# Pairs inside groups of eight fields move from the feature layout to the batch layout, with their sums on ScalarE

## The edit

**Who computes what.** Packs are put into four groups of four (eight fields). The 28 pairs inside a group are computed by batch units in the batch layout; the other pairs are 48 full feature units a quarter (`F_UNITS`), in 12 rounds of four. Half units and dense sums are gone.

**A batch unit** (`B_UNITS`: group, tile of 128 samples, part; 16 a quarter) has a pack of `xt` as weights (64 rows x 128 samples) and the pairs' matrices streaming, so products have samples on partitions: part 0 is pack 1 (128 columns) and pack 3 (384) against the group's earlier fields, part 1 is pack 2 (256) and the pairs inside packs (twice 64), each in both halves of the array. It takes a slot of the same `t_ps` ring. VectorE multiplies it in two instructions with the gathered rows in `raw` and writes `prod_a`, a ring of six. ScalarE sums every stretch of 64 columns by one activation that writes its accumulator to a column of `zb` (16 in part 0, 12 in part 1). Two transposes bring a quarter's `zb`, with the dense features in its last 16 columns, to the feature layout (`turn_sums`), and the first layer takes it as its fourth part.

**What follows.** `prep_ps` has two packs (a bank): from quarter 1 on a fill has four transposes and one copy. The sums of rounds 8 to 11 of a quarter are 16 of 256 columns, so z has three tiles. `raw` is a ring of six groups (24 packs); the gathers of a group wait for the batch products of six groups before. The first batch units stand at the head of quarter 0, and in the last quarter two batch units stand in each of the first eight rounds; between, 1 or 2 a round. The last quarter's first layer takes three of its parts before the last sums. Matrices come in the same number of columns.

```diff
-UNITS = [(k, tuple(range(m, min(m + 2, k)))) for k in range(1, PACKS) for m in range(0, k, 2)]
+F_UNITS = [(k, (m, m + 1)) for k in range(GROUP, PACKS) for m in range(0, k // GROUP * GROUP, 2)]
+B_UNITS = [(g, t, part) for g in range(GROUPS) for t in range(BT) for part in range(2)]
+SUMS = (8, 6)
...
+def batch_units(r):
+    q, at = divmod(r, ROUNDS)
+    if q == 0:
+        begin = {0: (0, 4), 2: (4, 6), 3: (6, 8), 6: (8, 10), 7: (10, 12), 11: (12, 16)}.get(at, (0, 0))
+    elif q < QUARTERS - 1:
+        begin = (at * NBU // ROUNDS, (at + 1) * NBU // ROUNDS)
+    else:
+        begin = (min(NBU, 2 * at), min(NBU, 2 * at + 2))
+    return [("B", q, u) for u in range(*begin)]
...
+def sums_after(r):
+    if r < EARLY_ROUNDS:
+        return []
+    if r < ROUNDS:
+        return [(0, u) for u in {10: (), 11: (12, 13)}.get(r, (r + 2,))]
+    own = [(q, u) for kind, q, u in ORDER[r] if kind == "B"]
+    return [(0, 14), (0, 15)] + own if r == ROUNDS else own
...
+                if n >= RING and at == 0:
+                    pool.wait_ge(prod_done, COUNT[("B",) + last_unit(n - RING)])
...
+            def sum_along(q, u):
+                g, t, part = B_UNITS[u]
+                own = nth(q, u) % ARING
+                act.wait_ge(prod_done, COUNT["B", q, u])
+                col = g * GROUP_SUMS + part * 2 * SUMS[0]
+                for n in range(2):
+                    for f in range(SUMS[part]):
+                        cells = prod_a[:, own, n, f * EMBED:(f + 1) * EMBED]
+                        last = nc.scalar.activation(cells, cells, ACT.Copy, accum_out=zb[:, q, t, col:col + 1])
+                        col += 1
+                last.then_inc(reduced, 1)
...
+                if nth(q, u) >= ARING:
+                    dve.wait_ge(reduced, nth(q, u) - ARING + 1)
+                dve.wait_ge(t_done, COUNT["B", q, u])
...
+                def against_first(n, pack, begin):
+                    cols = COL[g, pack]
+                    return nc.tensor.matmul(product[:, n, begin:begin + cols.stop - cols.start],
+                                            xt[n * EMBED:(n + 1) * EMBED, slot_of(q, GROUP * g + pack), t * P:(t + 1) * P],
+                                            k_sb[n * EMBED:(n + 1) * EMBED, cols], start=True, stop=True)
...
+                if part == 0:
+                    for pack, begin in ((1, 0), (3, 2 * EMBED)):
+                        for n in range(2):
+                            last = against_first(n, pack, begin)
+                else:
+                    for n in range(2):
+                        against_first(n, 2, 0)
+                    for c in range(2):
+                        for n in range(2):
+                            last = within(n, c)
...
+            def turn_sums(q):
+                pe.wait_ge(prep_copied, PREP_COUNT["turn", q] - 1)
+                pe.wait_ge(reduced, (q + 1) * NBU)
...
                for t in range(BT):
+                    last = nc.tensor.transpose(prep_ps[:, t * P:(t + 1) * P], zb[:, q, t, :], ident_sb[:])
+                last.then_inc(prep_done, 1)
...
+            def last_layers(q):
+                pe.wait_ge(prep_copied, PREP_COUNT["turn", q])
+                pe.wait_ge(z_copied, 2 * q + 1)
+                for piece in range(2):
+                    take_turn(TURN_OF["piece", q, piece])
+                    for m in (2 * piece, 2 * piece + 1):
+                        for part in (3, 0, 1):
+                            z_part(q, m, part)
+                feature_sums(LAST - 1)
```

More of the change, by code:

```diff
@@ new lines, in order @@
+def order():
+    out = []
+    for r in range(LAST):
+        q, at = divmod(r, ROUNDS)
+        feature = [("F", q, at * BURST + n) for n in range(BURST)]
+        batch = batch_units(r)
+        if q == 0:
+            out.append(batch + feature)
+        else:
+            out.append([x for n in range(BURST) for x in batch[n:n + 1] + feature[n:n + 1]])
+    return out
+ORDER = order()
+COUNT = {unit: n + 1 for n, unit in enumerate(x for units in ORDER for x in units)}
+QUARTER_DONE = [max(COUNT["F", q, NF - 1], COUNT["B", q, NBU - 1]) for q in range(QUARTERS)]
@@ new lines, in newest_pack, with first_round @@
+def newest_pack(unit):
+    kind, q, u = unit
+    return q * PACKS + (F_UNITS[u][0] if kind == "F" else B_UNITS[u][0] * GROUP + GROUP - 1)
+FILLS = [(p,) for p in range(PACKS)] + [(p, p + 1) for p in range(PACKS, QUARTERS * PACKS, 2)]
+FILL_OF = {p: j for j, packs in enumerate(FILLS) for p in packs}
+def first_round(j):
+    return min(r for r, units in enumerate(ORDER) for x in units if newest_pack(x) >= FILLS[j][0])
+FIRST_ROUND = [first_round(j) for j in range(len(FILLS))]
+EARLY_ROUNDS = 2
@@ L89, in piece_count, with turn_after, prep_uses @@
+def turn_after(r):
+    q, at = divmod(r, ROUNDS)
+    if q == QUARTERS - 1 and at == LAST_TURN_ROUND:
+        return q
+    return q - 1 if q and at == TURN_ROUND else None
 def piece_count(q, piece):
     return q * PER_QUARTER + sum(PIECE_BANKS[:piece + 1])
+def prep_uses():
+    out = []
+    for r in range(LAST):
+        if r < EARLY_ROUNDS:
+            out += [("fill", j) for unit in ORDER[r] for j in fills_before(unit)]
+        if turn_after(r) is not None:
+            out.append(("turn", turn_after(r)))
+        out += [("fill", j) for j in before_sums(r + 1) + after_sums(r + 1)]
+    return out
@@ L94, in turns @@
+PREP_COUNT = {use: n + 1 for n, use in enumerate(prep_uses())}
 def turns():
     out = []
[L97 to L101, removed]
+    for r, units in enumerate(ORDER):
+        out += units
+        if piece_after(r):
+            out.append(("piece",) + piece_after(r))
+    return out + [("piece", QUARTERS - 1, piece) for piece in range(PIECES)]
@@ L266, in _ @@
+            for r in range(LAST):
+                for kind, q, u in ORDER[r]:
+                    if kind == "F":
+                        feature_multiply(q, u, r)
+                    else:
+                        batch_multiply(q, u)
         @block.tensor
@@ L339, in layer @@
                 if piece < 2:
[L340 to L345 removed]
+                    for m in (2 * piece, 2 * piece + 1):
+                        for part in (3, 0, 1, 2):
+                            last = z_part(q, m, part)
                         last.then_inc(layer_done, 1)
```

473 lines of the change are left out of this document (275 added, 198 removed).

## The computation

```python
e = jnp.stack([tbl_0[ids[:, 0]], ..., tbl_31[ids[:, 31]]], axis=1)        # 1024 x 32 x 64
iu, ju = jnp.triu_indices(32, k=1)
z = jnp.einsum('bpe,fpe,bpf->bp', e[:, iu, :], kernel, e[:, ju, :])       # 1024 x 496
h = jnp.concatenate([z, dense_ctx], axis=1)                               # 1024 x 512
h = jnp.maximum(h @ W_top1 + b_top1, 0.0)                                 # 512
h = jnp.maximum(h @ W_top2 + b_top2, 0.0)                                 # 256
y = h @ W_top3
```

## Baseline

| what | value |
|---|---|
| median of 3 runs | 471.23 us (471.15 to 472.52) |
| the profiled execution | 471.08 us, its span 469.3 us |
| mean granted TensorE clock | 0.996 |
| 256 gathers | 944 ns each |
| 32 half units' three products on VectorE | 685, 427 and 417 ns |
| DMA | 19.41 MB, mean 41 GB/s |

### One profiled run, no edit

How to read it: one execution, slowest core, us unless ns; L and a number is a source line. 1 busy time by engine, 2 the same in 40 slices (tenths; PEclk the granted TensorE clock), 3 DMA queues, 4 the chain that set the end, 5 groups by cost and what they waited for, 6 DMA issues and landing times.

```text
span 469.3 us, 7916 instructions
## 1 busy us (share of the span) xinstructions
PE 438.2 (93%) x3432; PEld 263.1 (56%) x3432; DVE 305.6 (65%) x320; ACT 42.0 (9%) x101; POOL 241.9 (52%) x260
## 2 busy tenths in 40 slices
PE   0159999999999999999999999999999999999988
PEld 0036556556456765665556674565556765565646
DVE  0045878788774656788777456788787437878850
ACT  1000000100111110000011110000001110000002
POOL 5777777777777777777777777753300000000000
PEclk9998999999999999999999999999999999999999
DMA  4444454511111111111111111110000000000000
GB/s 125 110 114 135 134 168 154 162 28 27 27 27 28 27 27 29 27 26 30 27 30 25 27 29 27 27 22 13 11 3 0 1 1 0 1 1 1 0 1 0
DMA packets 11834, 19.41 MB, mean 41 GB/s; under 512 B 5141, under 2 KB 5785, under 8 KB 11673
## 3 DMA queue, kind: packets, MB, share of 16 engines
q0 software_dynamic: 8192, 8.40, 10.1%
q1 hardware_dynamic: 2592, 8.34, 5.6%
q10 hardware_dynamic: 1016, 2.17, 1.3%
HBM read 18.89 MB, written 0.00 MB: 40 GB/s over the span
## 4 chain that ended last, share of the span: by engine, by line
PE 91%; POOL 5%; issue 2%; DMA 1%; DVE 1%; ACT 0%; DVEq 0%
PE t_ps L289 46%; PE z_ps L321 23%; PE t_ps L343 6%; POOL raw L173 5%; PE prep_ps L307 4%; PE t_ps L295 3%; PE t_ps L352 3%; PE t_ps L290 1%; PE z_ps L324 1%; PE t_ps L358 1%; DVE prod L252 1%; DMA raw<-tbl,ids_sb 1%; PE z_ps L329 1%; DMA ids_sb<-ids 1%; ACT xt L192 0%
## 5 line engine op out<-in xcount | busy, mean ns | idle before, releaser
L252 DVE TENSOR_TENSOR prod<-t_ps,xt 128x1024 f32<-128x1024 f32 x224 | 259.1, 1215 | 93.1 <-PE t_ps L290 93.1
L173 POOL DMA_INDIRECT raw<-tbl,ids_sb x256 | 241.7, 944 | 93.7 <-issue 76.2
L289 PE MATMUL t_ps<-xt,k_sb 64*128 64x256 f32 x960 | 232.4, 390 | 0.0
L290 PE MATMUL t_ps<-xt,k_sb 64*128 64x256 f32 x960 | 232.4, 390 | 0.0
L289 PEld LDWEIGHTS t_ps<-xt,k_sb 64*128 64x128 f32 x960 | 172.3, 188 | 67.7 <-issue 26.6
L290 PEld LDWEIGHTS t_ps<-xt,k_sb 64*128 64x128 f32 x960 | 172.4, 189 | 0.0
L321 PE MATMUL z_ps<-prod,sel_sb 128*32 128x512 f32 x960 | 122.9, 599 | 0.5 <-DVE prod L260 0.5
L321 PEld LDWEIGHTS z_ps<-prod,sel_sb 128*32 128x32 f32 x960 | 26.3, 109 | 54.7 <-issue 46.5
L256 DVE TENSOR_TENSOR prod<-t_ps,xt 128x512 f32<-128x512 f32 x32 | 21.9, 685 | 53.2 <-PE t_ps L297 53.2
L307 PE MATMUL prep_ps<-ident_sb,raw 128*128 128x128 f32 x128 | 28.5, 305 | 27.8 <-DMA raw<-tbl,ids_sb 26.7
L192 ACT ACTIVATE xt<-prep_ps 128x256 f32<-128x256 f32 x64 | 24.5, 382 | 284.6 <-PE prep_ps L307 283.3
(11 more groups left out here) (15 smaller groups left out, 42.0 us busy)
## 6 DMA issues: line engine op xcount, KB each, us to landing
raw<-tbl,ids_sb POOLq DMA_INDIRECT x256, 2.5
w_sb<-w ACTq DMA_DIRECT2D x1, 1024.0 KB
k_sb<-kmat SPq DMA_DIRECT2D x1, 992.0 KB, 5.0
k_sb<-kmat SPq DMA_DIRECT2D x1, 896.0 KB
k_sb<-kmat SPq DMA_DIRECT2D x1, 864.0 KB, 4.5
k_sb<-kmat SPq DMA_DIRECT2D x1, 768.0 KB, 4.2
k_sb<-kmat SPq DMA_DIRECT2D x1, 736.0 KB, 4.0
k_sb<-kmat SPq DMA_DIRECT2D x1, 640.0 KB, 3.9
```

The source lines that it names most:

```text
L173: nc.gpsimd.indirect_dma_start(raw[:, p % RAW, t, f, :], None, tables[2 * k + f], bass.IndirectOffsetOnAxis(ap=ids_sb[:, q * BT + t, 2 * k ...
L252: nc.vector.tensor_tensor(prod[:, own], t_ps[:, slot], xt[:, here:here + 1, :].broadcast_to([P, 4, QB]), ALU.mult).then_inc(prod_done, 1)
L289: nc.tensor.matmul(t_ps[:, slot, i, :], k_sb[0:EMBED, cols], xt[0:EMBED, x, :], start=True, stop=True)
L290: last = nc.tensor.matmul(t_ps[:, slot, 2 + i, :], k_sb[EMBED:P, cols], xt[EMBED:P, x, :], start=True, stop=True)
```

## Timing with the edit

Change in run time: -4.3%.

The changed kernel takes 451.31 us (median of 4 runs, 450.36 to 452.43) beside 471.30 for the kernel before in the same runs: ratio 0.957, 95% interval 0.954 to 0.960. It is faster by 20.0 us; the forecast was 29.6 us. The time lies in the wide range of 430 to 461 us, but not in the 436 to 446 to which the prediction gave 0.56. The profiled execution took 451.06 us, its span is 449.3.

What follows compares the result with a forecast made beforehand. TensorE bounds the kernel: 469.3 - 10.9 - 3 x 11.8 + 0.4 + 6.0 - 0.7 = 428.7 us; waits of 4 + 6.0 + 1 give span 439.7, time 441.6. Range 436 to 446 (0.56), wide 430 to 461.

Steps and rivals of the forecast that it cites:

- What goes and comes on TensorE: TensorE's units, sums, fills and turns removed and added: -11.8 us a quarter, -10.9 in quarter 0.
- rival D: Narrow passes' weight loads don't overlap (+3.9 us a quarter) or 256-wide sums cost +27: 457 to 469 us; full form 0.02.
- ScalarE's sum: One 64-column activation with accumulator output on ScalarE, 896 in all: 0.26 us each, bounds 0.12 and 0.44.
- Rival B: Each ScalarE sum is an activation plus an accumulator read, 0.39 us: 461 us; 0.23 together with mild column-price forms.
- Place one: Change from quarter 0 to 1: TensorE waits 6.0 us for ScalarE's copy of packs 8 and 9, queued behind sums.
- VectorE's slot waits: In 20 rounds of six units the sixth waits some 0.2 us for VectorE's third product: 4 us.
- Transposes: Fills become eight of four transposes a quarter, 0.58 us each, saving 1.3; turning the batch sums adds 0.37.
- The start: TensorE waits for gathers until pack 7 at 45.6 us; round 2 begins near 52: +6.0 us, bounds 4 to 8.
- Place two: Last quarter, two batch units a round: ScalarE's 7.3 us of sums and 0.6 copy fit TensorE's 8.1; 1 us for jitter.
- The signs: Quarter about 97 us; wrong if last-quarter ScalarE exceeds 80%, narrow sums 2 us a round, or TensorE's VectorE waits 10 us.
- the mild forms of D: Narrow passes or 256-wide sums cost TensorE somewhat more than priced; 446 to 466 us, 0.23 together with dearer ScalarE sums.

Runs made afterwards that it cites:

- the repetition: The changed kernel run once more with no edit, as the mark for the other runs: 451.1 us, ratio 0.957 to the kernel before.
- neither edit alone: Changed kernel with round 0's sums before pack 7's transposes: 452.54 us; with pack 12's column load one pack later: 450.4 us.
- sums early: Changed kernel with round 0's sums done in round 1, before pack 7's transposes, instead of after round 1's transforms: 452.54 us, ratio 0.959.

## Looking back

### Why the prediction was right in sign and 10 us off in size

- **What goes and comes on TensorE: right.** Part 0 is 0.87 us, part 1 0.82 (0.86 and 0.85 forecast; part 0 is 0.98 at the head of a round less the 0.10 of the switch), a fill of four 0.59 (0.58), a turn 0.37, sums in sixteen narrow matmuls 1.86 a round (1.85). The 0.10 us for a narrow pass, taken from loads that started so in the earlier trace rows, was measured as 0.098: rival D is out. Here the two readings of the trace of before, a slope and a spacing, were enough.
- **ScalarE's sum: right in size, 0.24 us for 0.26, in part by luck.** The 0.26 was a middle between bounds, reasoned for one instruction with one more operand. Rival B was right that it is two instructions and wrong on the price, since they overlap as the earlier trace rows showed for two copies. The Trainium skill, "VectorE: DVE Perf Modes", section Two Vector instructions with no wait between them, counts two instructions for an accumulator output on VectorE; this trace shows the same on ScalarE.
- **Place one: right in place and cause, the size by luck.** 6.0 us of wait were forecast, with the copy done at 142.6; it was done at 146.7, because what stands ahead of it was late as well; TensorE was there at 142.7, not 136.6. The wait was 3.9 us. Only with the low clock behind it, which the term did not have, did the round lose 5.3 in the profiled execution and 6.2 in the repetition.
- **VectorE's slot waits: mis-sized, 4 us forecast, some 9.4 found.** The term was "some 0.2 us" for 20 rounds of six units. Those rounds lose 0.33 or more, the eight-unit round 0.69, and rounds with a single part 0 unit, which the term left out, 0.27: their feature units meet slots that a late product still holds. This is the largest part of the error (5.4). A slip in the working stands beside it: four products of 1.215 with 1.37 and 1.1 are 7.3 us of VectorE in a round, not 7.1.
- **Transposes: not in the sum, 3.3 us.** The working priced eight fills a quarter and one turn by their own length, and did not ask whether two stand together in front of the single bank that ScalarE empties. The term "+0.4 for a turn" was 0.9 in two of the quarters.
- **The start: 2.4 us late in the profiled execution, 0.6 to 2.4 in the eight that have it.** "Round 2 begins near 52" took the gathers' issue spacing for their landing. Pack 8's took 6.6 us to land instead of the usual 2.4, beside weight loads whose time the same change had set. In executions where TensorE came later than the gather, the low clock had made it late.
- **Place two: 1 us allowed**, some 0.4 used (the round of 6.08).
- **The signs.** ScalarE is busy for 57.1 of the 76 us from 326 to 402 (75%; 80% was the limit), the narrow sums take 1.86 us a round (2), and TensorE's waits for VectorE, some 9.4 us, only just stay under 10. Quarter to quarter it is 101.1 and 104.1 us, not 97.
- **The rivals.** The time fell into the band of B and the mild forms of D, but neither came about: a sum costs 0.24 us, a narrow pass 0.098. B's own sum has a slip: 11.5 us of ScalarE in rounds of 8.1 leave it 27 us behind after eight rounds, not 19, which puts B at 469 us.

From the forecast span of 439.7: + 5.4 (slots) + 3.3 (transposes) + 2.4 (start) - 0.7 (place one, 5.3 in this execution) - 0.6 (place two) = 449.5, against a span of 449.3.

### What to carry to other kernels

When work moves to an engine that was idle, its share of busy time says little; look for the one instruction in its queue that the bound engine will want soon, and count what stands before it in program order. Price each stage also by its buffers: two uses of one bank in a row, and rounds in which the consumer takes longer than the producer, cost waits that no duration in the old trace shows. At a start that waits for transfers, try the work in front and the transfers together: here neither edit alone gave a gain that could be told from the scatter, and both gave 4 us.

### What the runs showed of the hardware

- An activation of 64 columns with an accumulator output is recorded as an ACTIVATE of 244 ns and an ACTIVATION_READ_ACCUMULATOR of 190 ns, yet 28 of them take 6.68 us: 0.239 each.
- Idle time of TensorE of 3 to 4 us costs more than itself: behind waits of 3.9 (place one) and 3.5 us (sums early) its steps were 0.43 instead of 0.216. At place one the granted clock was 0.51 for 3.2 us, in the repetition 0.50 for 4.8.
- Two executions of one program differ in the clock at the start: from 44 to 56 us the granted clock was 0.86 as changed and 0.66 in the repetition, and round 0's sums took 1.85 and 2.53 us.
- Beside 1.2 MB of loads of weights the same gather landed 4.6 to 6.6 us after its issue (six profiled executions), with the loads moved away 2.8; the median of all 256 is 2.4.
- The same batch unit, with one switch, costs 0.98 us in front of feature units and 1.06 behind them.
